# A gated cross-attention block: x's sums ahead of the gates' tanh, the Hadamard matrix loaded behind the context

## The diff under test

Four moves, with no instruction added or taken away. On ScalarE the narrowed identity (`ident16`) and the gates' tanh are placed behind both tiles' sums, centring and squares. The Hadamard matrix is loaded by the sync queue behind the context and ahead of the weights; before, the scalar queue loaded it. On GpSimd the first five signed copies stand behind the scaling of context tile 1, and the other five behind the dequantisation of context tile 1.

```diff
@@ sync
             for k in range(KB):
                 sp.dma_start(tiles(ctx_sb[:, :], KB)[:, k, :], ctx_t[k]).then_inc(ctx_loaded[k], 16)
+            sp.dma_start(had[:, :], hadamard).then_inc(had_loaded, 16)
             for m, w in enumerate((w_gate, w_up, w_down)):
@@ gpsimd
-            signed(0, 5)
-            signed(5, 10)
             first_rsqrt(0)
             first_rsqrt(1)
             x_diagonal(0)
             x_diagonal(1)
             ctx_scaled(1)
+            signed(0, 5)
             ctx_scaled(3)
             ctx_dequantised(0)
             ctx_dequantised(1)
+            signed(5, 10)
             ctx_dequantised(3)
@@ scalar
             act.dma_start(ident[:, :], identity).then_inc(ident_loaded, 16)
-            act.dma_start(had[:, :], hadamard).then_inc(had_loaded, 16)
             act.dma_start(g_in[0:1, :], gates).then_inc(g_loaded, 16)
...
             act.activation(silu_warm, minus_half[:, 0:1], ACT.Silu)
-            act.wait_ge(ident_loaded, 16)
-            act.activation(ident16[:, :], ident[:, :], ACT.Copy).then_inc(ident16_made, 1)
-            act.wait_ge(g_loaded, 16)
-            act.activation(g_tanh[0:1, :], g_in[0:1, :], ACT.Tanh).then_inc(gates_tanh, 1)
             first_total(0)
             centred(0)
             first_total(1)
             first_squares(0)
             centred(1)
             first_squares(1)
+            act.wait_ge(ident_loaded, 16)
+            act.activation(ident16[:, :], ident[:, :], ACT.Copy).then_inc(ident16_made, 1)
+            act.wait_ge(g_loaded, 16)
+            act.activation(g_tanh[0:1, :], g_in[0:1, :], ACT.Tanh).then_inc(gates_tanh, 1)
             x_scaled(0)
             x_scaled(1)
```

## The computation

```python
x = x + tanh(g_xattn[0]) * xattn(layernorm(x), ctx)      # both sides rounded to fp8 steps,
                                                         # blocks of 1x128 (x) and 128x128 (ctx)
x = x + tanh(g_ffn[0]) * ffn(layernorm(x), w_gate, w_up, w_down)

def h_bitlinear(x, w):                    # ffn: silu(gate) * up, then down, each of this form
    xq = act_quant(fwht(x))               # Hadamard rotation, 8-bit codes per row
    wq = weight_quant(w)                  # ternary, by the mean of |w|
    return einsum('bsh,oh->bso', xq, wq)
```

## Baseline

| | |
|---|---|
| time, median of 3 runs | 96.62 us (93.57 to 96.66) |
| the profiled execution's own time | 93.0 us |
| its span on the slowest core | 91.0 us |
| spans of the 8 cores | 88.7 to 91.0 us |
| busy PE / DVE / ACT / POOL | 63.3 / 66.2 / 67.2 / 44.0 us |
| chain that ended last | PE 59%, DVE 17%, ACT 8%, issue 6%, DMA 5% |
| HBM traffic | 14.81 MB, 163 GB/s over the span |

### Profiler output for the unedited kernel

How to read it: one execution, slowest core, us unless ns; L and a number is a source line. 1 busy time by engine, 2 the same in 40 slices (tenths; PEclk the granted TensorE clock), 3 DMA queues, 4 the chain that set the end, 5 groups by cost and what they waited for, 6 DMA issues and landing times.

```text
span 91.0 us, 1103 instructions; the slowest of 8 cores (88.7 to 91.0 us)
## 1 busy us (share of the span) xinstructions
PE 63.3 (70%) x302; PEld 39.8 (44%) x302; DVE 66.2 (73%) x144; ACT 67.2 (74%) x104; POOL 44.0 (48%) x71
## 2 busy tenths in 40 slices
PE   0000012598999984827997999999999999817850
PEld 0000002498444462513633698765688885213310
DVE  1003599999992699699999987488456999796830
ACT  0619849886899779496989699999999999336100
POOL 1008686469760299970940000839999990000000
PEclk9999999999999999998599999999999999999998
DMA  1889999999999999999960000000000000000303
GB/s 12 222 224 353 273 306 339 302 378 328 346 328 306 302 338 342 324 342 324 353 248 7 0 0 0 0 0 0 7 0 0 0 0 0 0 0 0 109 6 115
DMA packets 3463, 14.87 MB, mean 163 GB/s; under 512 B 386, under 2 KB 1154, under 8 KB 1922
## 3 DMA queue, kind: packets, MB, share of 16 engines
q1 hardware_dynamic: 3168, 14.68, 49.9%
q10 hardware_dynamic: 290, 0.13, 0.8%
HBM read 14.29 MB, written 0.52 MB: 163 GB/s over the span
## 4 chain that ended last, share of the span: by engine, by line
PE 59%; DVE 17%; ACT 8%; issue 6%; DMA 5%; ACTq 1%; DVEq 1%
PE bank L1096 17%; PE bank L1152 8%; PE bank L1049 8%; PE bank L1020 7%; PE bank L1057 6%; PE bank L1056 6%; DMA cols<-gates_dram 5%; PE bank L1038 2%; DVE cam L637 2%; ACT ternary L418 2%; PE bank L1139 2%; DVE x_c L741 2%; ACT stage L456 1%; ACT x_c L451 1%; ACT x_c L446 1%
## 5 line engine op out<-in xcount | busy, mean ns | idle before, releaser
L418 ACT ACTIVATE ternary<-raw 128x2048 bf16<-128x2048 f32 x11 | 21.0, 1911 | 0.0
L1096 PE MATMUL bank<-ternary,xqT 128*128 128x512 bf16 x64 | 16.9, 403 | 0.8 <-issue 0.6
L362 POOL TENSOR_TENSOR raw<-raw 128x256 f32<-128x256 f32 x8 | 5.6, 735 | 12.0 <-DVE raw L814 12.0
L1056 PE MATMUL bank<-had_w,hi 128*128 128x256 f32 (+1 forms) x32 | 11.0, 362 | 0.0
L1001 PE MATMUL bank<-ident,cam 128*128 128x128 f32 x2 | 0.9, 461 | 14.1 <-DVE cam L637 14.1
L423 ACT ACTIVATE ternary<-raw,cols 128x2048 int16<-128x2048 f32 x5 | 9.9, 2005 | 1.1 <-DVE cols L722 1.0
L338 POOL TENSOR_SCALAR ternary<-raw,cols 128x2048 int16<-128x2048 f32 x4 | 9.0, 2243 | 3.0 <-DVE cols L722 3.0
L1057 PE MATMUL bank<-had_w,lo 128*128 128x256 f32 (+1 forms) x32 | 10.2, 336 | 0.0
L1096 PEld LDWEIGHTS bank<-ternary,xqT 128*128 128x128 bf16 x64 | 6.1, 103 | 7.3 <-issue 1.4
L1049 PE MATMUL bank<-ctx_sb,stage 128*128 128x512 f32 x16 | 8.6, 684 | 0.0
L801 DVE TENSOR_TENSOR lo<-bank,hi 128x512 fp32r<-128x512 f32 x8 | 5.5, 685 | 3.5 <-ACT hi L504 3.4
(11 more groups left out here) (118 smaller groups left out, 147.7 us busy)
## 6 DMA issues: line engine op xcount, KB each, us to landing
raw<-w_gate_dram SPq DMA_DIRECT2D x4, 1024.0 KB, 13.8
raw<-w_up_dram SPq DMA_DIRECT2D x4, 1024.0 KB, 23.7
raw<-w_down_dram SPq DMA_DIRECT2D x4, 1024.0 KB, 34.2
ctx_sb<-ctx_t_dram SPq DMA_DIRECT2D x4, 256.0 KB, 6.7
x_sb<-x_dram SPq DMA_DIRECT2D x2, 256.0 KB, 4.6
out_dram<-x_sb SPq DMA_DIRECT2D x4, 128.0 KB, 1.9
ident<-identity_dram ACTq DMA_DIRECT2D x1, 64.0 KB, 3.7
had<-hadamard_dram ACTq DMA_DIRECT2D x1, 64.0 KB, 5.9
```

Source lines behind the costliest of these rows:

```text
L362: pool.tensor_tensor(after[:, a, b, :], before[:, a, 0, :], before[:, a, 1, :], op).then_inc(cross_done, 1)
L418: act.activation(quarter(ternary, m, k), quarter(raw, m, k), ACT.Abs, accum_out=wpart[:, QUARTERS * m + k:QUARTERS * m + k + 1]).then_inc( ...
L1056: pe.matmul(dst, hi[:, s, P * i:P * (i + 1)], had_w[:, window:window + n, :], start=first, stop=False)
L1096: last = pe.matmul(dst[:, :], xqT[:, k, P * t:P * (t + 1)], ternary[:, m, at:at + D], start=(k == 0), stop=(k == KB - 1))
```

## Forecast, written ahead of the run

A serial chain between ScalarE and VectorE, not an engine's throughput, was taken as the bound. Saving 1.3 us and giving back 0 to 0.3 us, about 1.2 us net of 96.62 us, gave 95.3 us, range 91.8 to 96.3 us.

## Measured

Change in run time: +1.8%.

The changed kernel takes 95.22 us in the median (94.88 to 95.35, 4 runs); the kernel before, run beside it, 95.09 us (93.37 to 96.66, 4 runs). The medians are equal, while the ratio is 1.018, with a 95% interval from 1.013 to 1.023: the two executions of before at 96.6 us are left out of it as disturbed, while the four of the changed kernel, in which both dies had a slow pair of cores, are all in it. The profiled execution took 95.11 us, its span is 93.3 us.

What follows compares the result with a forecast made beforehand.

Steps and rivals of the forecast that it cites:

- The first step: Head of the serial chain on ScalarE: the first sum of x starts at about 5.4 us, not 6.75 us, saving some 1.3 us.
- The second step: ScalarE's and GpSimd's moved work fits into waits of 1.52 and 1.41 us or ahead of the last dequantisation; 0 to 0.3 us given back.
- The third: Sum over the whole kernel: 1.3 us saved less 0 to 0.3 us given back, about 1.2 us net.
- The step that failed: Whole kernel's time: about 1.2 us net taken off 96.62 us, giving a forecast of 95.3 us.
- The prediction's rival for a slower kernel: GpSimd's copies at twice their length delay last context tile and second x1 chain, 1 to 2 us beyond gain: 97.8 us; chance 0.08.

## Review

### Why the prediction was right on the head start and wrong on the time

The main cause of the measured outcome, 1.8% slower against executions of before that ran at full clock, is TensorE's granted clock. In all ten executions of the changed kernel at least one pair of cores had a mean clock of 0.84 to 0.86; in the two that have a trace these cores fell from full speed to 0.81 of it at 24.0 to 25.2 us, in the attention, and were still there at 76 us. In the first profiled execution the four such cores took 92.5 to 93.3 us and the other four, with the same instructions, 87.8 to 89.1 us: about 4 us lost. The forecast of 95.3 us was met in its number, by 95.22 us, but not in its meaning: it stood for a faster kernel. The hit is luck: the 96.62 us that it started from and all four executions after the change happened to be of the kind with fallen cores, which the forecast did not know. With the context that the attention multiplies set to zero, and nothing else changed, none of six executions fell and the median was 91.08 us, where the unchanged kernel on the same chip took 95.37 us.

- The first step, that the sum of x waits for the gates' copy and would start 1.3 us earlier ahead of it, was right in its mechanism and mis-sized. The first sum started at 4.37 us on the slowest core, in place of 6.75 us, since x's first tile was there before the 5.3 us that the median of both copies gave. The context's first read came 1.9 us earlier. Half of this mechanism was missed: the gates were late because the Hadamard load stood ahead of them in the scalar queue. With that load and GpSimd's signed copies moved and ScalarE's order left as it was, the tanh ran at 4.25 to 4.62 us on all cores, and the kernel took 91.0 to 91.4 us when no pair fell, against a median of 92.71 us before.
- The second step, that what is moved fits into waits and gives back 0 to 0.3 us, was right in what it gave back, and had one length wrong: the second five copies took 2.20 us in place of about 1.3 us. A weight load waited 0.52 us behind them, but TensorE stayed busy without a gap (1.00 us in each us from 25 to 28 us), so this cost nothing.
- The third, the sum of 1.2 us net, holds when executions with a fallen pair are compared with such executions: 96.46 us before and 95.31 us after, 1.15 us. Without a fallen pair the gain is somewhat larger, 1.6 us, if 92.71 us before is put against the 91.08 us of the same instructions with a zero context.
- The step that failed is the last, taking this sum off 96.62 us as if the clock were given, so that the clock's part in the change was put at nothing. The rows came from an execution of 93.0 us in which no core was at 0.81, while 96.62 us is, by its level, the time of an execution with a fallen pair (its clocks are not on record). The two levels of the time before, 93.6 and 96.6 us, stood in its three executions and were taken for scatter. They are two clocks, 3.7 us apart over 30 executions (92.71 and 96.46 us), and the kernel before fell in 19 of 30 executions, the changed one in 10 of 10. With counts this small the rise is likely, not certain. The prediction's rival for a slower kernel, GpSimd's copies at twice their length holding back the last context tile, was not it: with the second five copies moved behind that tile the kernel still fell in 4 of 5 executions.

What the fall needs is shown: real values in the attention's context. Real values are not enough by themselves, since with them the kernel before escaped in 11 of 30 executions. Why the changed order makes the fall so frequent is open. It is not the GpSimd copies beside the attention by themselves: with these copies and the Hadamard load moved but ScalarE's order left as it was, the kernel fell in 2 of 5 executions. That all cores now reach their matmuls closer together was only argued, and the traces, which count each core from its own first instruction, can't show it. What they have speaks against it as the sole reason: with the second five copies moved behind the last context tile, a pair fell with first products of x at 17.00 and 15.31 us, and in the kernel with only the copies and the load moved no core fell in an execution with starts of 16.19 to 16.62 us. Cores were staggered in no run on purpose. With the sums alone moved ahead the kernel fell in 1 of 10, against 12 of 19 of before on the same chip, so the odds do depend on the order of work.

The traces hold a regularity that no experiment went after. In the seven traces with the real context, both cores of each of the seven pairs that fell had reached full speed by 21.8 us of their own span. Of the 21 pairs that did not fall, 20 had a core that reached it at 22.0 us or later. The order of work moves this time, as the first product of x starts at 15.7 to 16.8 us in the changed kernel and at 16.5 to 18.5 us before. This may be the way from the order to the odds; it is a reading of few traces behind the event, and not shown.

### What to carry to other kernels

When the times of one kernel lie at two levels, read each core's span and granted clock before anything is taken off their median: a change of 1 us is hard to see under a clock that is worth 4 us, and a median of such times moves with the odds of the clock. Forecast each level for itself, and compare executions of the same clock. A small copy that something waits for should be issued ahead of larger ones in its queue; here that move, together with GpSimd's copies, brought nearly the whole head start without any change on ScalarE.

### What the runs showed of the hardware

- The clock fell to 0.81 by pairs of neighbouring cores: one pair, two, three or all four, on one die or both. The page "TensorE: Matmul & The Clock Gate" of the Trainium skill speaks of the whole die; here one pair alone was the commonest case, 27 of 43 executions with a fall, and the measurement decides.
- The fall depends on the data: the same instructions fell in 6 of 6 executions with the real context and in 0 of 6 with a zero one, though only 16 of some 300 matmuls read it.
- It lasts: 0.81 from 25 us on, still there at 60 to 76 us, with a bf16 matmul of 512 columns at 437 ns in place of 379 ns in the trace.
- Five signed copies on GpSimd took 1.35 us at 15 us and 2.20 us at 22.8 us, when VectorE made the context's codes. At 25.7 us, beside a sum of weights on VectorE, they took 1.35 us again.
